# A new static order of the work items of four engines in a two-branch attention kernel

## The chip, the cores and the metric

The kernel runs on the 8 cores of one Trainium2 chip. Each core takes 2 of the 16 sequences and does all of the work on them; the cores exchange nothing. The metric is the device time of a launch in microseconds, that of the slowest core. The profile is one execution of its own, read on its slowest core (core 2). The engines are TensorE (PE), ScalarE (ACT), VectorE (DVE), GpSimd (POOL) and SyncE (SP), which issues the DMAs. All times below are in microseconds (us) unless ns is said.

## The reference

The input `x` has 16 sequences of 256 tokens of 128 features. It is normalised once (`xn`), goes through two branches, and the branches are multiplied.

```
xn = layernorm(x)
# branch s: causal attention inside a sequence, keys and values are xn itself
q = xn @ w_dec;  p = softmax(mask(q @ xn.T));  c = p @ xn
s = tanh(concat(xn, c) @ w_out.T + b_out)
# branch g: two layers, each on h = shift_token(x), which takes the upper half of the
# features from the token before
q, k, v = split(h @ wqkv)            # 8 heads of 64
q, k = rotary_xpos(l2norm(q) * q_scale, l2norm(k) * k_scale)
o = local_attention(q, k, v)         # windows of 64 tokens, and the window before
x = x + o @ wo
h = layernorm(shift_token(x)) * ln_g + ln_b
a, b = split(h @ w1 + b1);  x = x + (a * gelu(b)) @ w2 + b2
# the answer
out = x_in + s * silu(g)
```

## The kernel before

A core has 512 tokens, that is 4 tiles of 128 tokens (two to a sequence). With 2 layers there are 8 passes of a tile through a layer, numbered 0 to 7 (`n`): passes 0 to 3 are layer 0, passes 4 to 7 are layer 1 of the same tiles. All weights are loaded once and stay in SBUF. SP issues the loads at the start in a fixed order, later a small copy of the values for each pair of tiles (`v_mid`), and at the end the four stores.

A pass is cut into some 60 to 80 items. An item is one short Python function that issues some instructions of one engine, with its waits on semaphores ahead of them. These are the items that the text speaks of, by engine; `f(n)` is item `f` of pass `n`:

- PE: `x_transpose` (the tile's features to partitions), `q_project`, `k_project`, `v_project` (3 matmuls of 512 columns each, with the weights split in a high and a low part; lines 997 to 1005), `q_transpose` (L1040), `k_transpose` (L1048), `scores` (L1069 to L1086), `p_transpose_even` and `_odd` (L1095), `apply_values` (L1116, L1117), `o_transpose` (L1124), `output` (L1133), `shift` (L1151 to L1156), `norm_transpose` (L1169), `up` (three to a pass, L1185), `down` (L1194); for the other branch `dec_query`, `dec_tokens`, `dec_scores`, `dec_transpose`, `dec_context`, two of each; and 50 `keep_busy` matmuls on zeros (L964), which fill PE's waits at the start.
- ACT: `token_shift` (L559, L560), `k_square` and `q_square` (L570, L576), `k_ln` (L582), `k_invert` (L590), `q_ln` (L596), `q_invert` (L604), the copies out of PSUM `v_copy` (L612), `q_copy` (L619), `k_copy` (L627), `p_copy_even` and `_odd` (L646), `o_copy` (L653), `norm_copy` (L661); `exps_even` and `_odd` (4 activations each, L637), `gelu` (three to a pass, L674), `round_weights` (L547).
- DVE: `k_sums`, `q_sums`, `k_clip`, `q_clip` (L788 to L809), `q_rope` (L818, L819), `k_rope` (L827, L828), `max_even` and `_odd` (L835), `inverse_sums` (L843), `norm_values` (L850), `x_add` (L862), `ffn_stats` (L868, L750), `ffn_norm` (L753), `hidden` (three to a pass, L885), `ffn_add` (L894), `tables` (products of the rotation tables with a layer's scales, L743), `in_norm`, `hT_rest`, `half_answer`, `gated_sum`.
- POOL: `q_sum` (L482) and `k_sum` (L495) add the two halves of the rotation, `q_inverse` and `k_inverse` are four short operations each (a Newton step for 1/sqrt of the norms, L461 to L467), `q_norm` (L488) and `k_norm` (L501) multiply with the result, `inverse_std` (L444, L446) is 1/sqrt of a variance, `split_weights` (L454) the low part of a weight block, `add_b2` (L510).

How a pass hangs together: a projection goes to PSUM; ACT squares it, DVE sums and clips the squares and does the rotation, ACT takes logarithm and exponential for a first guess of the inverse root, POOL improves it, adds the rotation's halves and multiplies; PE transposes q, ACT copies it, PE transposes k in the same PSUM bank (so `k_transpose(n)` waits for `q_copy(n)`), ACT copies k, and `scores(n)` starts. Maxima (DVE), exponentials (ACT), transposes (PE), copies (ACT), `apply_values` (PE), division (DVE), transpose, copy, `output`, `x_add`, and then the feed-forward half. `apply_values(n)` also waits for `k_copy(n+1)`, because it writes to the PSUM bank that the q and k transposes of the next pass have used. Most buffers in SBUF are double, most PSUM banks are single.

ACT holds one set of activation functions at a time. `k_ln`, `k_invert`, `q_ln`, `q_invert`, `exps` need one set, `gelu`, `tanh`, `silu_tanh` another; `with_tables` (line 522) puts a table load (L525) ahead of an item where the set changes in the order written. Copies and squares belong to either.

What comes first on an engine is set by hand: the table `ORDER` (line 50) gives every item of every function a number, 1 to 628 over all four engines, and each engine issues its items in the order of their numbers:

```python
def in_order(steps):

    every = [(ORDER[name][item], name, item) for name in steps for item in range(len(ORDER[name]))]
    return [(steps[name], item) for _, name, item in sorted(every)]
```

The numbers are seen by nothing else; the waits stand in the functions and are the same in any order. An engine goes through its list strictly in turn: an item whose input is late holds all that stand behind it on its engine.

Of the kernel before, what the change touches and what calls it, by code (L numbers as in the profile page):

```python
# [58 lines left out]
        "dec_scores": [98, 176],
        "dec_transpose": [117, 194],  # L60
        "q_transpose": [119, 159, 207, 259, 343, 398, 474, 512],
        "dec_context": [127, 210],
        "k_transpose": [134, 173, 220, 283, 360, 406, 482, 520],
# [1271 lines left out]
```

## Time and profile before

| | us |
|---|---|
| median of 3 runs | 121.51 (121.49 to 121.52) |
| the profiled execution | 122.14 |
| its span on core 2, the slowest | 120.4 |
| spans of the other cores | 118.9 to 119.7 |

The span is from the first to the last instruction of a core; 1.74 us of the profiled execution lie around it. The mean granted clock of TensorE is 1.0 of full speed on all cores, 0.999 on core 3.

| engine, core 2 | busy us | share of the span | instructions |
|---|---|---|---|
| PE matmul | 106.3 | 88% | 1134 |
| PE weight load (beside the matmuls) | 86.9 | 72% | 1134 |
| ACT | 93.7 | 78% | 251 |
| DVE | 83.0 | 69% | 229 |
| POOL | 66.6 | 55% | 136 |

A row of a timeline has the start in us from the span's start, the duration, the engine, the line of the kernel, the operation, what is written and read, and in brackets how long the engine was idle before it and which event ended that. PE's operations are pipelined: an item of four transposes lasts about 0.6 us but PE's queue moves on after 0.44.

### The profile page before, as it was taken

To read this page: it belongs to the slowest core of one execution; us is meant where nothing else is said; L and a number is where in the kernel's file an instruction comes from. 1 tells how busy PE (TensorE), PEld (TensorE's weight loads), DVE (VectorE), ACT (ScalarE), POOL (GpSimd) and SP (SyncE) were. 2 spreads that over 40 slices of the span, in tenths; PEclk is the share of its full clock that TensorE was granted. 3 is DMA by queue.
4 is the path that set the end of the run, shared out by engine and by line. 5 is a ranking of instruction groups with operands and counts; after the bars stand their busy time and mean duration, and the time that the engine had idled before them with its cause. 6 is when DMAs were issued, how large, how long until landed. Compare 5 with 4: busy or idle time off the path is not lost.

```text
span 120.4 us, 3324 instructions; the slowest of 8 cores (118.9 to 120.4 us)
## 1 busy us (share of the span) xinstructions
PE 106.3 (88%) x1134; PEld 86.9 (72%) x1134; DVE 83.0 (69%) x229; ACT 93.7 (78%) x251; POOL 66.6 (55%) x136
## 2 busy tenths in 40 slices
PE   6948999899997899899899999998989899899790
PEld 4625868578697689598678778877767778689570
DVE  1448999986597864589858935978694056474673
ACT  4137679869999799649989999979959989793450
POOL 0500988988874899654782893486398200341200
PEclk9999999999999999999999999999999999999999
DMA  4689986400000000300000030000000003000001
GB/s 64 165 254 342 308 273 172 111 3 0 5 3 0 5 0 0 89 5 0 0 0 3 19 77 0 5 0 0 0 5 0 0 5 89 3 5 25 21 1 44
DMA packets 3744, 6.33 MB, mean 53 GB/s; under 512 B 542, under 2 KB 1694, under 8 KB 3728
## 3 DMA queue, kind: packets, MB, share of 16 engines
q1 hardware_dynamic: 3728, 6.12, 18.4%
q8 instruction: 9, 0.15, 0.5%
q14 instruction: 7, 0.06, 0.2%
HBM read 4.79 MB, written 0.26 MB: 42 GB/s over the span
## 4 chain that ended last, share of the span: by engine, by line
PE 44%; POOL 16%; DVE 12%; ACT 10%; issue 9%; DMA 6%; SPq 1%; DVEq 1%; POOLq 1%; ACTq 0%
DMA wqkv_sb<-in_wqkv 6%; PE psum L1185 5%; PE psum L1095 5%; PE psum L1133 4%; PE psum L1116 4%; POOL qa L488 3%; PE psum L1124 2%; PE psum L1048 2%; PE psum L997 2%; PE psum L1040 2%; POOL qa L482 2%; POOL ka L495 2%; POOL rstd L446 2%; PE psum L1081 2%; PE psum L1005 2%
## 5 line engine op out<-in xcount | busy, mean ns | idle before, releaser
L637 ACT ACTIVATE prob<-psum,nmax 128x128 f32<-128x128 f32 x64 | 17.7, 380 | 1.6 <-DVE nmax L835 1.4
L1185 PE MATMUL psum<-hnT,w_sb 128*114 128x128 f32 (+1 forms) x96 | 14.5, 281 | 0.4 <-DVE hidT L885 0.2
L525 ACT ACT_TABLE_LOAD x10 | 12.8, 1283 | 0.9 <-PEq L1328 0.7
L997 PE MATMUL psum<-wqkv_hi,hT_hi 128*128 128x512 f32 x24 | 11.5, 479 | 2.2 <-issue 1.8
L1185 PEld LDWEIGHTS psum<-hnT,w_sb 128*114 128x114 f32 (+1 forms) x96 | 11.8, 177 | 1.9 <-issue 0.8
L495 POOL TENSOR_TENSOR ka<-ka,kb 128x512 f32<-128x512 f32 x8 | 10.2, 1275 | 4.6 <-DVE kb L828 4.6
L444 POOL TENSOR_SCALAR var_eps<-mean_var 128x1 f32<-128x1 f32 x12 | 2.8, 234 | 17.9 <-DVE mean_var L750 17.7
L482 POOL TENSOR_TENSOR qa<-qa,qb 128x512 f32<-128x512 f32 x8 | 10.2, 1274 | 3.8 <-DVE qb L819 3.8
L835 DVE TENSOR_REDUCE nmax<-psum 128x4 f32<-128x512 f32 x16 | 10.4, 684 | 2.2 <-PE psum L1086 2.2
L885 DVE SCALAR_TENSOR_TENSOR hidT<-psum,b_sb,gl 114x128 f32<-114x128 f32 (+1 forms) x24 | 8.1, 348 | 4.8 <-ACT gl L674 4.5
L674 ACT ACTIVATE gl<-psum,b_sb 114x128 f32<-114x128 f32 (+1 forms) x24 | 8.5, 366 | 3.1 <-PE psum L1185 2.3
L646 ACT ACTIVATE pT<-psum 128x512 f32<-128x512 f32 x16 | 9.3, 613 | 0.5 <-PE psum L1095 0.5
L1095 PE MATMUL psum<-ident,prob 128*128 128x128 f32 x64 | 9.5, 276 | 0.2 <-ACT prob L637 0.2
L1002 PE MATMUL psum<-wqkv_lo,hT_hi 128*128 128x512 f32 x24 | 9.6, 399 | 0.0
L964 PE MATMUL psum<-warm 128*128 128x256 bf16 x50 | 8.3, 319 | 1.2 <-DVE warm L729 1.2
L1117 PE MATMUL psum<-v_sb,pT 128*64 128x65 f32 x128 | 9.2, 225 | 0.0
L1133 PE MATMUL psum<-wo_sb,oT 128*128 128x128 f32 x64 | 8.7, 279 | 0.2 <-ACT oT L653 0.2
L501 POOL TENSOR_TENSOR ka<-ka,k_rnorm 128x512 f32<-128x512 f32 x8 | 8.3, 1043 | 0.7
L488 POOL TENSOR_TENSOR qa<-qa,q_rnorm 128x512 f32<-128x512 f32 x8 | 8.3, 1043 | 0.7
L454 POOL TENSOR_TENSOR wqkv_lo<-wqkv_sb,wqkv_hi 128x512 fp32r<-128x512 f32 x4 | 5.1, 1276 | 6.3 <-ACT wqkv_hi L547 6.3
L1095 PEld LDWEIGHTS psum<-ident,prob 128*128 128x128 f32 x64 | 7.3, 141 | 1.7 <-ACT prob L637 0.9
L1005 PE MATMUL psum<-wqkv_hi,hT_lo 128*128 128x512 f32 x21 | 8.4, 400 | 0.0
(132 smaller groups left out, 314.6 us busy)
## 6 DMA issues: line engine op xcount, KB each, us to landing
wqkv_sb<-in_wqkv SPq DMA_DIRECT2D x6, 256.0 KB, 10.8
v_mid<-v_sb SPq DMA_DIRECT2D x8, 130.0 KB, 2.3
w_sb<-in_w SPq DMA_DIRECT2D x1, 682.0 KB
wo_sb<-in_wo SPq DMA_DIRECT2D x1, 512.0 KB, 10.1
late_sb<-in_late SPq DMA_DIRECT2D x1, 450.5 KB, 9.6
decode_sb<-in_decode SPq DMA_DIRECT2D x1, 448.0 KB, 7.9
rotate_sb<-in_rotate SPq DMA_DIRECT2D x1, 384.0 KB, 7.1
w_sb<-in_w SPq DMA_DIRECT2D x1, 342.0 KB
```

Of the source, the lines that this page charges most:

```text
L482: pool.tensor_tensor(qa[:, n % 2], qa[:, n % 2], qb[:, n % 2], ALU.add).then_inc(q_summed, 1)
L488: pool.tensor_tensor(heads(qa[:, n % 2]), heads(qa[:, n % 2]), q_rnorm[:, n % NT, :].unsqueeze(2).broadcast_to([P, HEADS, DH]), ALU.mult). ...
L495: pool.tensor_tensor(ka[:, n % 2], ka[:, n % 2], kb[:, n % 2], ALU.add).then_inc(k_summed, 1)
L525: act.preload_act_table_set(name)
L637: ins = act.activation(prob[:, n % 2, e, j * P:(j + 1) * P], S[e][:, j * P:(j + 1) * P], ACT.Exp, bias=nmax[:, n % 2, e, j:j + 1])
L835: dve.tensor_reduce(nmax[:, n % 2, e, :], S[e].rearrange("p (j k) -> p j k", j=4), AXX, ALU.max, negate=True).then_inc(nmax_ready, 1)
L997: pe.matmul(bank, hi, wqkv_hi[:, l, i], start=True, stop=False)
L1002: last = pe.matmul(bank, hi, wqkv_lo[:, l, i], start=False, stop=n == 0)
L1005: last = pe.matmul(bank, lo, wqkv_hi[:, l, i], start=False, stop=True)
L1095: ins = pe.transpose(S[e][:, c * P:(c + 1) * P], prob[:, n % 2, e, c * P:(c + 1) * P], ident[:])
L1133: ins = pe.matmul(O[:, 0:D], oT[:, n % 2, c, :], wo_sb[:, l, c, :], start=c == 0, stop=c == NCH - 1)
L1185: ins = pe.matmul(bank[0:H, cols], w1_sb[:, l, f], hnT[:, n % 2], start=True, stop=True)
```

## The change

Every item keeps its instructions, its operands and its waits. Only the numbers in `ORDER` are new, and by them the order of the items within each engine's list. The numbers were found with other assumed durations of POOL's short operations. The number of table loads on ACT stays at ten. The diff, cut to the functions that the text speaks of:

```diff
 ORDER = {
-        "k_project": [56, 104, 140, 196, 288, 340, 412, 471],
-        "q_project": [47, 82, 122, 156, 302, 353, 418, 469],
-        "v_project": [77, 108, 164, 254, 321, 365, 446, 504],
-        "scores": [145, 183, 227, 313, 376, 433, 492, 536],
-        "apply_values": [189, 241, 293, 371, 429, 496, 524, 558],
-        "output": [212, 268, 330, 392, 457, 517, 541, 581],
-        "shift": [223, 278, 339, 403, 466, 545, 553, 587],
-        "norm_transpose": [240, 292, 352, 417, 489, 557, 580, 600],
-        "up": [248, 262, 266, 296, 297, 309, 357, 362, 387, 422, 426, 443, 522, 526, 531, 563, 568, 577, 585, 593,
-        601, 604, 608, 610],
-        "q_square": [52, 102, 133, 186, 307, 359, 428, 473],
-        "q_copy": [130, 165, 211, 269, 350, 402, 478, 516],
-        "k_copy": [139, 178, 224, 286, 364, 424, 486, 523],
-        "exps_odd": [160, 202, 249, 342, 408, 468, 508, 547],
-        "o_copy": [209, 261, 311, 388, 445, 513, 537, 576],
-        "norm_copy": [243, 294, 354, 419, 501, 559, 583, 602],
-        "tables": [48, 49, 228, 233],
-        "q_rope": [58, 110, 147, 208, 312, 368, 442, 479],
-        "k_sum": [115, 141, 167, 258, 300, 394, 432, 498],
-        "k_inverse": [109, 158, 197, 242, 327, 375, 437, 510],
-        "q_inverse": [99, 150, 187, 235, 333, 373, 461, 494],
-        "q_norm": [103, 153, 191, 246, 338, 389, 467, 506],
-        "k_norm": [126, 162, 203, 273, 347, 399, 444, 514],
-        "add_b2": [251, 308, 355, 405, 465, 562, 565, 588],
-        "k_ln": [91, 146, 179, 234, 320, 372, 427, 499],
-        "k_invert": [96, 148, 182, 239, 322, 374, 430, 500],
+        "k_project": [50, 101, 140, 198, 286, 337, 414, 463],
+        "q_project": [48, 76, 121, 156, 290, 342, 417, 466],
+        "v_project": [84, 106, 164, 253, 302, 372, 430, 501],
+        "scores": [146, 182, 230, 312, 380, 441, 490, 536],
+        "apply_values": [188, 240, 296, 369, 421, 493, 524, 561],
+        "output": [213, 266, 333, 398, 456, 516, 545, 578],
+        "shift": [223, 275, 341, 404, 468, 541, 559, 584],
+        "norm_transpose": [239, 294, 356, 420, 507, 558, 585, 599],
+        "up": [246, 251, 264, 300, 305, 309, 363, 366, 376, 424, 426, 437, 522, 526, 531, 562, 567, 576, 590, 592,
+        602, 604, 607, 610],
+        "q_square": [52, 90, 137, 191, 297, 348, 434, 469],
+        "q_copy": [124, 167, 214, 276, 350, 405, 477, 515],
+        "k_copy": [141, 178, 225, 287, 365, 416, 485, 523],
+        "exps_odd": [159, 203, 247, 339, 399, 465, 506, 548],
+        "o_copy": [208, 262, 328, 391, 438, 512, 537, 575],
+        "norm_copy": [241, 298, 360, 422, 517, 560, 588, 601],
+        "tables": [49, 51, 176, 229],
+        "q_rope": [58, 108, 143, 206, 299, 359, 440, 475],
+        "k_sum": [117, 158, 195, 258, 301, 371, 427, 509],
+        "k_inverse": [102, 149, 204, 248, 329, 397, 453, 502],
+        "q_inverse": [95, 142, 185, 236, 334, 379, 460, 492],
+        "q_norm": [107, 153, 190, 244, 340, 385, 467, 496],
+        "k_norm": [126, 163, 209, 277, 352, 401, 473, 514],
+        "add_b2": [274, 288, 345, 406, 470, 554, 556, 595],
+        "k_ln": [89, 144, 180, 234, 322, 390, 447, 497],
+        "k_invert": [96, 145, 186, 237, 325, 394, 449, 498],
...
```

Written out as the order of an engine's list, the moves that the text speaks of are these ("a | b" is a ahead of b):

- POOL. Before: `q_norm(0) | k_inverse(0) | k_sum(0)`; after: `k_inverse(0) | q_norm(0) | k_sum(0)`. Before: `q_sum(1) | k_sum(1) | q_inverse(1) | q_norm(1) | k_inverse(1) | k_norm(1)`; after: `q_sum(1) | q_inverse(1) | k_inverse(1) | q_norm(1) | k_sum(1) | k_norm(1)`. `add_b2(2)` goes from behind `k_norm(4)` to ahead of `inverse_std(6)` and `k_norm(4)`. Before: `k_sum(6) | k_inverse(6) | k_norm(6) | q_sum(6) | q_inverse(6) | add_b2(4) | q_norm(6)`; after: `k_sum(6) | q_sum(6) | k_inverse(6) | q_inverse(6) | q_norm(6) | add_b2(4) | k_norm(6)`.
- PE. `q_project(4)` and `v_project(4)` go from behind `up(4)` and `down(1)` to behind `k_project(4)` and `up(3)` (item numbers of `up` count three to a pass here: items 3 to 5 are pass 1); `o_transpose(2)` from ahead of `scores(3)` to behind `down(1)`; `k_project(5)` from behind to ahead of `shift(2)`, `q_project(5)` to right behind it. `up` item 8 goes from behind `o_transpose(3)` to ahead of `scores(4)`, `down(2)` and `q_transpose(5)` from behind to ahead of `output(3)`, `p_transpose(4)` to ahead of `k_transpose(5)`. Before: `up` items 9, 10 `| apply_values(4)`; after: `apply_values(4) |` them. Both projections of pass 7 go ahead of `shift(4)`; `norm_transpose(4)` from ahead of `scores(6)` to behind `v_project(7)`; `shift(7)` ahead of `norm_transpose(6)`.
- ACT. `round_weights(5)` from behind `k_ln(3)` to behind `o_copy(1)`; `o_copy(2)` from ahead of `gelu` item 5 to behind the table load and the four items `k_ln(4)` to `q_invert(4)`; `k_ln(5)` and `k_invert(5)` from ahead of `gelu` item 6 to behind item 8, around `o_copy(3)`; `exps_odd(4)` from behind `token_shift(6)` to right behind `exps_even(4)`; `p_copy_odd(4)` and `k_copy(5)` ahead of `k_square(6)`; `q_square(6)` from ahead of `gelu` item 9 to behind item 10; `norm_copy(4)` from ahead of `exps_even(6)` to ahead of `p_copy_even(6)`.
- DVE. `tables(2)` from behind `ffn_stats(0)` to behind `q_clip(2)`; `dec_add(0)` to behind `q_rope(2)`; `q_rope(4)` ahead of `hidden` item 3; `q_rope(5)` ahead of `k_rope(5)`; `q_rope(6)` behind `hidden` item 10 as before, `k_sums(6)` and `k_clip(6)` now between.
- The filler matmuls `keep_busy` are dealt out anew: 17 instead of 19 ahead of `x_transpose(0)`.

## Rows read from the trace of the kernel before

**Rows 1.** The page's head and its chain of waits, by engine
```profile
span 120.4 us, 3324 instructions; the slowest of 8 cores (118.9 to 120.4 us)
...
PE 44%; POOL 16%; DVE 12%; ACT 10%; issue 9%; DMA 6%; SPq 1%; DVEq 1%; POOLq 1%; ACTq 0%
```

**Rows 2.** Busy time by engine, 16 to 113 us, with granted clock
```profile
16.00:113.00 97.00, 90.00 (x1038) 75.25 (x1039) 69.62 (x181) 83.02 (x223) 61.25 (x123) 1.00 0.10 25
```

**Rows 3.** Timeline of PE, 30 to 77 us: start, us, instruction, [idle before, releaser]
```profile
30.74 0.41 PE L1069 MATMUL psum<-win_mask,ident_bf 64*64 64x512 bf16 x4 [0.26 <-issue]
...
39.07 0.41 PE L1069 MATMUL psum<-win_mask,ident_bf 64*64 64x512 bf16 x4 [0.65 <-ACT kT L627]
...
49.72 0.47 PE L997 MATMUL psum<-wqkv_hi,hT_hi 128*128 128x512 f32 x1 [0.30 <-ACT hT_hi L560]
...
60.62 0.63 PE L1040 MATMUL psum<-ident,qa 128*128 128x128 f32 x4 [0.21 <-POOL qa L488]
...
76.16 0.24 PE L1116 MATMUL psum<-v_sb,pT 128*64 128x65 f32 x1
```

**Rows 4.** Timeline of POOL, 23 to 63 us
```profile
23.21 1.28 POOL L495 TENSOR_TENSOR ka<-ka,kb 128x512 f32<-128x512 f32 x1
24.45 0.21 POOL L461 TENSOR_TENSOR newton<-q_ssq_c,q_guess 128x8 f32<-128x8 f32 x1
...
25.30 0.20 POOL L467 TENSOR_TENSOR q_rnorm<-newton,q_guess 128x8 f32<-128x8 f32 x1
25.64 1.04 POOL L488 TENSOR_TENSOR qa<-qa,q_rnorm 128x512 f32<-128x512 f32 x1
...
27.84 1.04 POOL L501 TENSOR_TENSOR ka<-ka,k_rnorm 128x512 f32<-128x512 f32 x1
...
39.55 0.74 POOL L446 TENSOR_TENSOR rstd<-var_eps,minus_half 128x1 f32<-128x1 f32 x1
...
61.40 1.04 POOL L501 TENSOR_TENSOR ka<-ka,k_rnorm 128x512 f32<-128x512 f32 x1
```

**Rows 5.** Groups by line: busy us, mean ns | idle before, releaser
```profile
L525 ACT ACT_TABLE_LOAD x10 | 12.8, 1283 | 0.9 <-PEq L1328 0.7
...
L446 POOL TENSOR_TENSOR rstd<-var_eps,minus_half 128x1 f32<-128x1 f32 x12 | 7.0, 584 | 1.0
```

**Rows 6.** Timeline of ACT, 54 to 77 us
```profile
54.48 0.59 ACT L653 ACTIVATE oT<-psum 128x512 f32<-128x512 f32 x1
...
65.49 1.28 ACT L525 ACT_TABLE_LOAD   x1
66.79 0.62 ACT L674 ACTIVATE gl<-psum,b_sb 114x128 f32<-114x128 f32 x2
...
72.26 1.14 ACT L637 ACTIVATE prob<-psum,nmax 128x128 f32<-128x128 f32 x4
...
75.31 0.60 ACT L627 ACTIVATE kT<-psum 128x512 f32<-128x512 f32 x1
...
75.88 0.60 ACT L576 ACTIVATE q_sq<-psum 128x512 f32<-128x512 f32 x1
```

**Rows 7.** Timeline of POOL, DVE, PE and ACT, 79 to 96 us
```profile
79.18 1.04 POOL L501 TENSOR_TENSOR ka<-ka,k_rnorm 128x512 f32<-128x512 f32 x1
79.42 0.68 DVE L819 TENSOR_TENSOR qb<-psum,rope_l 128x512 f32<-128x512 f32 x1
...
86.37 0.66 PE L1048 MATMUL psum<-ident,ka 128*128 128x128 f32 x4
...
89.81 0.44 ACT L661 ACTIVATE hnT<-psum,late_sb 128x128 f32<-128x128 f32 x1
...
95.70 0.24 PE L1116 MATMUL psum<-v_sb,pT 128*64 128x65 f32 x1 [0.45 <-ACT kT L627]
```

**Rows 8.** Timeline of PE, the first filler matmuls
```profile
1.18 3.87 PE L964 MATMUL psum<-warm 128*128 128x256 bf16 x19 [1.18 <-DVE warm L729]
...
5.46 1.36 PE L964 MATMUL psum<-warm 128*128 128x256 bf16 x11
```

More of the change, by code:

```diff
@@ L59 @@
[L59 to L63, printed above, removed]
-        "scores": [145, 183, 227, 313, 376, 433, 492, 536],
-        "p_transpose_even": [161, 200, 250, 345, 409, 477, 509, 548],
-        "p_transpose_odd": [169, 218, 256, 349, 415, 480, 515, 552],
-        "apply_values": [189, 241, 293, 371, 429, 496, 524, 558],
@@ new lines @@
+        "q_project": [48, 76, 121, 156, 290, 342, 417, 466],
+        "dec_tokens": [66, 152],
+        "dec_query": [64, 131],
+        "v_project": [84, 106, 164, 253, 302, 372, 430, 501],
+        "dec_scores": [93, 177],
+        "dec_transpose": [116, 194],
+        "q_transpose": [118, 160, 210, 260, 346, 393, 472, 511],
+        "dec_context": [125, 207],
+        "k_transpose": [136, 173, 221, 283, 361, 410, 481, 519],
+        "scores": [146, 182, 230, 312, 380, 441, 490, 536],
+        "p_transpose_even": [161, 201, 249, 349, 400, 476, 508, 549],
@@ new lines @@
+        "p_transpose_odd": [168, 217, 255, 351, 407, 478, 513, 553],
+        "apply_values": [188, 240, 296, 369, 421, 493, 524, 561],
[4 more added lines that the diff above has]
+        602, 604, 607, 610],
+        "down": [271, 317, 389, 445, 539, 587, 613, 617],
@@ new lines @@
+        "keep_busy_late": [566, 621, 622, 624],
+        "round_weights": [31, 38, 54, 228, 232, 265],
+        "token_shift": [25, 43, 97, 114, 282, 332, 408, 458],
+        "k_square": [61, 109, 147, 216, 292, 344, 419, 474],
+        "dxw_copy": [75, 165],
+        "q_square": [52, 90, 137, 191, 297, 348, 434, 469],
+        "dq_copy": [68, 148],
+        "dec_masks": [70],
+        "v_copy": [94, 133, 183, 279, 306, 377, 450, 532],
+        "win_masks": [122],
+        "dec_exps": [104, 187],
@@ new lines @@
+        "norm_copy": [241, 298, 360, 422, 517, 560, 588, 601],
+        "gelu": [257, 259, 268, 303, 310, 314, 370, 373, 382, 429, 432, 442, 525, 530, 535, 568, 571, 580, 596, 603,
+        606, 609, 612, 615],
+        "silu_tanh": [564, 593, 619, 626],
+        "in_stats": [10, 21, 71, 77],
+        "in_norm": [19, 33, 88, 103],
+        "hT_rest": [36, 53, 105, 139, 285, 336, 412, 462],
+        "tables": [49, 51, 176, 229],
+        "k_rope": [91, 129, 157, 245, 295, 367, 423, 491],
+        "k_sums": [65, 119, 166, 220, 308, 375, 433, 487],
@@ new lines @@
+        "k_clip": [85, 127, 171, 224, 319, 387, 439, 494],
+        "q_sums": [69, 123, 162, 202, 318, 355, 446, 483],
+        "dec_bias": [80, 172],
+        "q_clip": [79, 128, 175, 211, 321, 358, 448, 486],
+        "q_rope": [58, 108, 143, 206, 299, 359, 440, 475],
+        "dec_max": [100, 184],
+        "dec_inverse": [138, 196],
+        "dec_add": [150, 212],
+        "max_even": [151, 189, 238, 326, 388, 452, 495, 540],
+        "max_odd": [154, 192, 242, 331, 392, 459, 499, 542],
+        "x_add": [218, 273, 338, 402, 464, 520, 550, 583],
@@ new lines @@
+        "ffn_stats": [226, 281, 343, 409, 471, 547, 569, 586],
+        "ffn_norm": [235, 289, 353, 418, 504, 555, 579, 597],
+        "hidden": [261, 263, 270, 304, 313, 316, 374, 383, 384, 431, 436, 443, 528, 533, 538, 572, 581, 582, 598,
+        605, 608, 611, 614, 616],
+        "ffn_add": [278, 324, 396, 451, 544, 591, 618, 623],
+        "half_answer": [546, 594, 620, 627],
+        "gated_sum": [574, 600, 625, 628],
+        "inverse_std": [14, 24, 78, 87, 231, 284, 347, 413, 479, 551, 573, 589],
```

71 lines of the change are left out of this document (16 added, 55 removed).

## The prediction

> **What bounds the kernel now.** I read the page's head and its chain of waits first [rows 1], then the window from 16 to 113 us, in which everything past the loading happens [rows 2], then the timelines of the engines. The chain is spread over TensorE (PE, 44%), POOL (16%), DVE (12%) and ACT (10%): no engine alone sets the end. But PE is busy for 90.0 of the 97.0 us of that window, and no matmul is added or removed, so a reorder can win at most the other 7.0 us. They lie in many small idle stretches ahead of PE's items, each with the step that ended it: `scores` at 30.74, 39.07, `k_project` at 49.72, `q_transpose` at 60.62 and others [rows 3]. So the question is by how much PE's queue comes earlier at fixed places. I call that the lead, and walk from place to place in the new order with the durations of the rows. An item starts when the item ahead of it on its engine has gone and its inputs are there; back to back, each engine keeps the pace of the rows.
>
> **The change part by part.**
>
> *16 to 38 us: lead 0.35.* POOL is full here. Today `k_sum(1)` (1.28) comes ahead of `q_inverse(1)`, and each norm starts right behind the factor it waits for: `q_norm(1)` 0.14 after the last step of `q_inverse(1)` ended (25.50 to 25.64), `k_norm(1)` likewise [rows 4]. In the new order `k_inverse(1)` stands between `q_inverse(1)` and `q_norm(1)`, and `k_sum(1)` between `q_norm(1)` and `k_norm(1)`. Back to back, POOL's steps overlap by 0.04, so each of the two starts comes up to 0.18 earlier, and `k_norm(1)` ends at about 28.57 instead of 28.88 (27.84 + 1.04). `k_transpose(1)` and `k_copy(1)` follow it, and `scores(1)` starts near 30.3 instead of 30.74, its 0.26 idle gone [rows 3]. In the same stretch `q_norm(0)` goes behind `k_inverse(0)` and comes 1.05 later (24.45 to 25.50 is one such inverse); `k_norm(0)` ends where it ended, and `k_transpose(0)` waits for that one. `dec_add(0)` goes behind `q_rope(2)` and is ready about when `dec_tokens(1)` wants it. I cost both at nothing, behind `q_project(2)` and `scores(0)` on PE; if that cover is gone, each costs up to 0.3.
>
> *38 to 50 us: lead 0.55.* `tables(2)` is moved from just behind `ffn_stats(0)` to an idle stretch of DVE some 9 us earlier. Beside it and `tables(3)` the `rstd` of tile 0 took 0.74, where its group's mean is 0.584 [rows 4, 5]; with half of the neighbours gone I take back 0.15 (both ends: 0 and the 0.3 for its two operations). The Trainium skill, SBUF — State Buffer, section "SBUF: two separate sides", says that a VectorE operation with two SBUF inputs and a GpSimd one exclude each other for a whole instruction; by that rule the whole 0.3 would be won, and the sum would be 0.15 better. The row shows a stretch of 0.16, not a block for a whole operation, and I go by it. `round_weights(5)` (0.62) is moved from here to behind `o_copy(1)`, where it delays `gelu(2)` by nothing, because that waits for `up(2)`. `k_project(4)` starts at 49.17 instead of 49.72.
>
> *50 to 62 us: lead 0.2.* `q_project(4)` and `v_project(4)`, 0.69 each, come before work that waits, and `k_project(5)` before `shift(2)`; they fill PE's waits, as that of 0.21 before `q_transpose(4)` [rows 3]. Against it: `o_copy(2)`, done at 55.07 today [rows 6], now stands behind a table load and four small activations that wait for `q_clip(4)`, and ends at 57.4; `output(2)` starts at 57.6, where it started before, and its lead of 0.6 is used up there. The projections give it back (0.8 at `q_transpose(4)`), but `k_transpose(4)` then waits for POOL: `k_norm(4)` ends at 62.26 instead of 62.44 [rows 4], since `add_b2(2)` (0.41) was put ahead of it.
>
> *62 to 76 us: lead 1.1.* This is where most is won. `k_ln(5)` and `k_invert(5)` leave the place ahead of the third switch of activation tables, and `k_square(5)` follows an earlier `k_project(5)`, so the load starts at 63.76 instead of 65.49 and `gelu(6)` at 65.07 instead of 66.79 [rows 6]. `up(8)` and `down(2)` can then run around `scores(4)`. The next load goes ahead of `o_copy(3)`; `o_copy(3)` ends at 69.0 and `output(3)` waits 0.1. `exps_odd(4)` comes before `q_copy(5)` and `token_shift(6)`, at 70.04 instead of 72.26, both `p_copy` follow, and `k_copy(5)` starts at 73.05 instead of 75.31. `apply_values(4)`, which waited for it at 76.16 [rows 3], starts at 74.0. `up(9)` and `up(10)` (1.0 us of PE) now come behind it: 2.15 - 1.0 = 1.1.
>
> The Trainium skill, ScalarE: Activation LUTs, section "What ACT_TABLE_LOAD costs", gives a switch as 1.28 us of load and 1.38 of drain. Here the load takes 1.283 on the mean and `gelu(6)` starts 0.02 behind the end of one (65.49 + 1.28 to 66.79) [rows 5, 6]; there is no drain, and the row decides. By the page `output(2)` and `output(3)`, whose copies now stand behind a load, would come 1.4 later (E below).
>
> *76 to 88 us: lead 1.35.* Tile 6 becomes one string. `q_square(6)`, at 75.88 today, goes behind the table load, `gelu(9)` and `gelu(10)` and ends at 77.1; `q_rope(6)` ends at 78.8 instead of 80.10. On POOL `q_sum(6)` (1.27), `k_inverse(6)`, `q_inverse(6)` (1.05 each), `q_norm(6)` (1.04) and `add_b2(4)` (0.41) now come before `k_norm(6)`, which was done at 80.22: with starts between, 5.9 behind `q_rope(6)`, so 84.7. `k_transpose(6)` starts at 85.0 instead of 86.37 [rows 7].
>
> *88 us to the end: lead 1.25, kept.* `norm_copy(4)` (0.44) goes from 89.81 to just ahead of the two `p_copy(6)` and `k_copy(7)`: costs 0.1 to 0.15. `norm_transpose(4)` no longer stands ahead of `scores(6)`. `apply_values(6)`, which waited 0.45 for `k_copy(7)` at 95.70 [rows 7], starts at 94.45. Behind it the order changes only beside the chain (`ffn_stats(6)` later, `shift(7)` ahead of `norm_transpose(6)`, neither of them ahead of what the chain waits for), so the end comes 1.25 earlier.
>
> *0 to 16 us.* Filler matmuls are dealt out anew around the first transposes and `dec_query(0)` goes forward; the second weight block's landing, then `q_rope` and `in_norm(2)`, set the pace. Between 0.2 earlier and 0.3 later; I take 0.
>
> Sum: span 120.4 - 1.25 = 119.15, the profiled execution 122.14 - 1.25 = 120.9, and the median of the runs, 0.63 below that execution, 121.51 - 1.25 = 120.26, rounded to 120.3. Each of the seven places carries an error of some 0.2; added as independent that is 0.5, so 119.7 to 120.8 if the walk holds.
>
> **The rivals.**
>
> *A. The string of tile 6 decides (slower).* From `apply_values(4)` on, the new order needs: 2.15 to the end of `up(10)`, 0.9 to the end of `q_square(6)`, 1.75 on DVE to the end of `q_rope(6)`, 5.9 on POOL, 0.3 for `q_copy(6)`: 11.0 us to `k_transpose(6)`. Today it is 86.37 - 76.16 = 10.2 [rows 3, 7], because `k_norm(6)` and `q_square(6)` are done early. So the string costs 0.8 more, and everything hangs on `apply_values(4)` being early. If it starts later than 75.4 the change loses; if `exps_odd(4)` stays where it was, because `k_ln(5)` and the load reach ACT late, the end is 0.8 late less what is filled elsewhere: 122.0. For it: DVE, ACT and POOL have no slack along it. Against it: 1.4 us must vanish between 62 and 74.
>
> *B. Half of it is given back.* My walk leaves ACT under 0.2 idle between `exps_even(6)` and `k_copy(7)`, and `norm_copy(4)` in front of `k_copy(7)` costs its whole 0.44; with another 0.25 lost at `output(2)` or `k_norm(4)` the end is 0.55 to 0.6 earlier: 120.9. For it: both places are exact to a few tenths only.
>
> *C. No change.* What is filled in one place only moves the same wait to the next, as between 57 and 62, where 0.6 came and went: 121.5. Against it: today's waits have different releasers at each place.
>
> *D. The clock.* The first 19 fillers take 3.87 us and the next 11 take 1.36 [rows 8]: 0.20 and 0.12 each, the levels of 1.2 and 2.4 GHz, and the granted clock is 1.00 from there to 113 us [rows 2]. The new order stops the fillers after 17, at about 4.65, for `x_transpose(0)` at 5.3. If the clock were not up by then, the two first projections and `dec_tokens` would take double, 2.5 us more, of which 1 is waited out anyway: 121.5 - 1.25 + 1.5 = 121.8.
>
> *E. A load with a tail.* If ACT stood still behind each table load, both orders would pay at ten loads, but only the new one has two of PE's copies behind them: 1.4 late at `output(3)` against a lead of 1.25 gives 121.7. Rows 6 show no such pause.
>
> **How the numbers follow.** The walk 0.57; B 0.18; C 0.09; A 0.11; D 0.04; E 0.01. A measurement of this kernel tells a change from none at about 0.2%, 0.24 us. The walk and B are faster (0.75), C is the same (0.09), A, D and E are slower (0.16). The time is that of the walk, 120.3, its own range 119.7 to 120.8. For eight in ten I take 119.5 to 121.8: it holds the walk, B and C, and cuts off A and a walk that is too careful.
>
> **What would show it.** Right: `gelu(6)` near 65, `k_copy(5)` near 73, `apply_values(4)` near 74, `k_transpose(6)` near 85, `apply_values(6)` near 94.5, about 5.8 us of PE idle between 16 and 113. `output(2)` no earlier than before. Wrong: `apply_values(4)` after 75.4 (A); a wait of `k_copy(7)` on ACT's own queue (B); fillers of 0.20 us after 5 us (D).

## The result, and the profile after

The new order is a little faster. 20 launches of it have a median of 120.72 us (119.99 to 121.38), 20 of the kernel before, on the same chip, 121.52 (from 121.06); the ratio is 0.9924, with a 95% interval of 0.9902 to 0.9946. The forecast was 120.3. A launch more than 1.5% above the fastest of its kernel, or in which one half of the cores ran over 1% behind the other at a lower clock, is left out of the ratios, and counts of launches below leave it out too. The profiled execution took 121.16 with a span of 119.4 on core 2, against 122.14 and 120.4.

The page's head, the chain of waits and the cores of the changed kernel (span, mean granted clock of TensorE):

```profile
span 119.4 us, 3322 instructions; the slowest of 8 cores (117.3 to 119.4 us)
...
PE 54%; DVE 14%; ACT 11%; issue 8%; POOL 7%; DMA 3%; DVEq 1%; ACTq 0%; POOLq 0%
```

```profile
core 2: 119.4 us, clock 0.986
```

PE's share of the chain rose from 44% to 54% and POOL's fell from 16% to 7% [rows 1]: by this chain less of the path waits for POOL. But the cores lie 117.3 to 119.4, 2.1 apart where they lay 1.5 apart, and the slowest has a clock of 0.986. To see what happened, cut the program in two at an item that both kernels have at the same place, the first matmul of `dec_scores(0)` (L1225), and take the first instruction of the last `gated_sum` (L941) as its end. Timelines of PE and DVE, core 2, before and then after:

```profile
16.17 0.33 PE L1225 MATMUL psum<-dec_mask,ident_bf 128*128 128x384 bf16 x1
...
117.78 0.29 DVE L941 SCALAR_TENSOR_TENSOR gate<-gate,s_all 128x128 f32<-128x128 f32 x1
```

```profile
16.39 0.33 PE L1225 MATMUL psum<-dec_mask,ident_bf 128*128 128x384 bf16 x1
...
116.75 0.29 DVE L941 SCALAR_TENSOR_TENSOR gate<-gate,s_all 128x128 f32<-128x128 f32 x1
```

From mark to mark it is 101.61 before and 100.36 after, 1.25 less. I call this stretch the body. It is nearly the same on all cores of an execution: 101.51 to 101.65 before (median 101.61), 100.34 to 100.59 after (median 100.40). So the walk from 16 us on gave what it was to give. Ahead of the first mark the changed kernel is 0.22 later on this core, but that is not yet what the new order costs there. The first instruction that reads the input starts when its transfer has landed, and in this execution that was 0.49 later; DVE, core 2, before and then after:

```profile
3.26 0.29 DVE L758 BATCH_NORM_STATS2 stats<-x_in 128x6 f32<-128x128 f32 x1 [1.79 <-DMA x_in<-in_x]
```

```profile
3.75 0.29 DVE L758 BATCH_NORM_STATS2 stats<-x_in 128x6 f32<-128x128 f32 x1 [2.28 <-DMA x_in<-in_x]
```

From there to the first mark the two need 12.91 and 12.64. What the start costs has to be read from many cores and launches.

The places of the walk in the profile after, by engine:

```profile
30.49 0.41 PE L1069 MATMUL psum<-win_mask,ident_bf 64*64 64x512 bf16 x4
...
38.97 0.41 PE L1069 MATMUL psum<-win_mask,ident_bf 64*64 64x512 bf16 x4 [0.79 <-ACT kT L627]
...
49.30 0.48 PE L997 MATMUL psum<-wqkv_hi,hT_hi 128*128 128x512 f32 x1 [0.30 <-ACT hT_hi L560]
...
57.77 0.71 PE L1133 MATMUL psum<-wo_sb,oT 128*128 128x128 f32 x4 [0.34 <-ACT oT L653]
...
74.42 0.27 PE L1116 MATMUL psum<-v_sb,pT 128*64 128x65 f32 x1
...
85.40 0.44 PE L1048 MATMUL psum<-ident,ka 128*128 128x128 f32 x2
...
94.74 0.24 PE L1116 MATMUL psum<-v_sb,pT 128*64 128x65 f32 x1 [0.46 <-ACT kT L627]
```

```profile
63.07 0.24 ACT L596 ACTIVATE q_log<-q_ssq_c 128x8 f32<-128x8 f32 x1
...
63.46 0.58 ACT L627 ACTIVATE kT<-psum 128x512 f32<-128x512 f32 x1
64.05 1.28 ACT L525 ACT_TABLE_LOAD   x1
65.35 0.63 ACT L674 ACTIVATE gl<-psum,b_sb 114x128 f32<-114x128 f32 x2
...
73.42 0.60 ACT L627 ACTIVATE kT<-psum 128x512 f32<-128x512 f32 x1
```

```profile
39.32 0.57 POOL L446 TENSOR_TENSOR rstd<-var_eps,minus_half 128x1 f32<-128x1 f32 x1
...
61.54 1.04 POOL L501 TENSOR_TENSOR ka<-ka,k_rnorm 128x512 f32<-128x512 f32 x1
...
84.07 1.04 POOL L501 TENSOR_TENSOR ka<-ka,k_rnorm 128x512 f32<-128x512 f32 x1
```

Against the rows of before the reader takes off the 0.22 first. `scores(1)` leads by 30.74 - 30.49 + 0.22 = 0.47, `scores(2)` by 0.32, `k_project(4)` by 0.64, `output(2)` by 0.00, `apply_values(4)` by 1.96, `k_transpose(6)` by 1.19, `apply_values(6)` by 1.18 [rows 3, 7]. PE's busy time from 16 to 113 us went from 90.00 [rows 2] to

```profile
16.00:113.00 97.00, 91.17 (x1047) 76.79 (x1049) 70.34 (x183) 84.31 (x227) 61.40 (x123) 1.00 0.10 26
```

that is 5.83 idle where 7.0 were.

**A loss lies ahead of 16 us, in the clock.** PE of core 2 after, to be read beside rows 8:

```profile
1.18 3.68 PE L964 MATMUL psum<-warm 128*128 128x256 bf16 x17 [1.18 <-DVE warm L729]
5.80 0.33 PE L984 MATMUL psum<-ident,xn 128*128 128x128 f32 x1 [0.94 <-DVE xn L753]
5.96 1.15 PE L964 MATMUL psum<-warm 128*128 128x256 bf16 x9
8.19 0.45 PE L984 MATMUL psum<-ident,xn 128*128 128x128 f32 x1 [1.08 <-DVE hT_lo L779]
8.43 1.49 PE L964 MATMUL psum<-warm 128*128 128x256 bf16 x6
9.57 0.78 PE L997 MATMUL psum<-wqkv_hi,hT_hi 128*128 128x512 f32 x1
```

The clock was up at `x_transpose(0)`: 0.33 for it, and 9 fillers in 1.15, 0.13 each, the level of 2.4 GHz. It was down at `x_transpose(1)`, 2.4 later: 6 fillers in 1.49, 0.25 each, the level of 1.2 GHz. The windows (busy time of PE first, the granted clock third from the end) say the same:

```profile
7.00:8.00 1.00, 0.11 (x1) 0.00 (x0) 0.79 (x3) 0.54 (x2) 0.17 (x1) 1.00 0.91 341
8.00:9.00 1.00, 0.81 (x4) 0.65 (x5) 0.96 (x3) 0.87 (x3) 0.00 (x0) 0.50 1.04 355
...
10.00:11.00 1.00, 1.00 (x4) 0.71 (x3) 0.86 (x4) 0.00 (x0) 0.00 (x0) 0.50 0.85 315
```

PE stood idle for 0.94 and for 1.08 around its nine fillers, and after that the granted clock was 0.50 for some 3 us. In the kernel before this core had 0.26 and 0.54 there. Core 6 of the changed kernel's execution, with 0.66 and 1.09, kept its clock: its next six fillers took 0.14 each. The first projections ran at half pace, and `q_rope(0)` on DVE waited 0.96 for their square:

```profile
11.87 0.69 DVE L818 TENSOR_TENSOR qa<-psum,rope_l 128x512 f32<-128x512 f32 x1 [0.96 <-ACT q_sq L576]
```

It was no accident of the profiled execution. In 10 of the 20 launches some core had a mean granted clock of 0.986, mostly one alone, and not always the same; these launches have a median of 120.94. The ten others have 120.22. The medians of the spans of single cores are 119.1 (12 records at 0.986) and 118.0 (148 others), and a launch is as long as its slowest core. Not all of that 1.1 need be the clock, as an input that lands late makes a core late by itself.

### The profile page after: what moved, and what is told of

Its sections match the earlier page's. It is cut to its first block, busy times and chain, and to the rows that moved or that the text cites. A ratio compares the mean times of both kernels' runs of the same rounds, so it can differ in the third digit from the quotient of the medians.

```text
span 119.4 us, 3322 instructions; the slowest of 8 cores (117.3 to 119.4 us)
## 1 busy us (share of the span) xinstructions
PE 107.1 (90%) x1132; PEld 88.3 (74%) x1134; DVE 83.1 (70%) x229; ACT 93.7 (79%) x251; POOL 66.6 (56%) x136
## 4 chain that ended last, share of the span: by engine, by line
PE 54%; DVE 14%; ACT 11%; issue 8%; POOL 7%; DMA 3%; DVEq 1%; ACTq 0%; POOLq 0%
PE psum L1185 7%; PE psum L1116 6%; PE psum L1133 4%; PE psum L1095 4%; PE psum L997 3%; POOL rstd L446 3%; PE psum L1002 3%; PE psum L1124 3%; PE psum L1005 3%; DMA x_in<-in_x 3%; PE psum L1194 2%; ACT L525 2%; PE psum L1081 2%; PE psum L1048 2%; ACT pT L646 2%
## 5 line engine op out<-in xcount | busy, mean ns | idle before, releaser
L482 POOL TENSOR_TENSOR qa<-qa,qb 128x512 f32<-128x512 f32 x8 | 10.2, 1274 | 3.6 <-DVE qb L819 3.6
L964 PE MATMUL psum<-warm 128*128 128x256 bf16 x50 | 9.3, 338 | 1.2 <-DVE warm L729 1.2
L964 PEld LDWEIGHTS psum<-warm 128*128 128x128 bf16 x50 | 5.9, 123 | 3.5 <-DVE warm L729 1.2
L1133 PEld LDWEIGHTS psum<-wo_sb,oT 128*128 128x128 f32 x64 | 7.8, 192 | 0.8 <-ACT oT L653 0.5
```

Of the source, the lines that this page charges most:

```text
L964: pe.matmul(S_EVEN[:, 0:2 * P], warm[:, 0:P], warm[:, 0:2 * P], start=True, stop=True)
L1133: ins = pe.matmul(O[:, 0:D], oT[:, n % 2, c, :], wo_sb[:, l, c, :], start=c == 0, stop=c == NCH - 1)
```

## Experiments

Every kernel here differs from one of the two in numbers of `ORDER` only. The body is given as the median over the eight cores of its trace.

### The start

**before_again.** The kernel before, for the clocks of its launches (no edit).

> The kernel before, unchanged, for the granted clock of each core in each launch. In 11 of the 20 launches of the changed kernel some core has a mean granted clock of 0.986, and they take 120.72 to 121.38 us; the nine without take 119.99 to 120.93, mostly under 120.5. Theory 1 (the thinner fillers of the new order let TensorE's clock fall back in the first 12 us on a core whose input lands late): no core at 0.986 here, or in 1 or 2 launches of 10 at the most; 121.5 us. Theory 2 (any order suffers it, it belongs to the arrival of the data): about half of the launches have such a core here too; 121.5 us as well. In the trace, from dec_scores(0) to the last gated_sum: 101.6 us by both.

(The launches at 0.986 are 10, not 11; the eleventh, 120.93, had 0.995.) Measured: 121.37 us, ratio 1.0005 (0.9987 to 1.0023). Here, and in the launches of the kernel before beside it, no core had 0.986 by itself. This chip showed another thing: in 4 of 10 launches, and 9 of 32 of the kernel before, two neighbours among cores 0 to 3 had 0.98 to 0.99 together. That happens later, from 15 us to some 24, at a granted clock of 0.81 (last section). It must be kept apart from the first kind. Theory 2 does not hold: in 42 launches of the order before there was no single core at 0.986.

**fill_19_11**, **stats_back** and **fill_and_stats.**

```diff
-        "keep_busy": [..., 18, 20, 23, ..., 34, 35, 40, 41, 42, 44, 46, 47, ...
+        "keep_busy": [..., 18, 20, 20.2, 20.4, 23, ..., 34, 35, 35.2, 35.4, 40, 47, ...
```

```diff
-        "in_stats": [10, 21, 71, 77],
+        "in_stats": [10, 10.5, 71, 77],
```

> The changed kernel with as many fillers as before ahead of the first two x_transposes: 19 and 11 in place of 17 and 9; the four come from the six behind x_transpose(1). Nothing else moves. Theory 1 (the fillers hold the clock): no launch or hardly one with a core at 0.986, median 120.2 us, ratio to the kernel before 0.989. Theory 2 (the arrival of the data alone, fillers make no difference): 120.7 us, about half of the launches with such a core. Theory 3 (the later in_stats(1) of the new order, which puts x_transpose(1) 2.40 us behind x_transpose(0) where it was 2.07, opens the gap in which the clock falls): 120.7 us or a little less, launches with 0.986 remain. From dec_scores(0) to the end 100.35 us by all three.

> The changed kernel with in_stats(1) back right behind in_stats(0) on DVE, the fillers as in the changed kernel. x_transpose(1) should come 2.05 to 2.1 us behind x_transpose(0), not 2.40. Theory 3 (this gap lets the clock fall): hardly a launch with a core at 0.986, 120.2 us. Theory 1 (the number of fillers): launches with 0.986 stay, 120.5 to 120.7 us. Theory 2: 120.7 us. From dec_scores(0) to the end 100.35 us by all.

> Both: 19 and 11 fillers and in_stats(1) back. By theories 1 and 3 alike no launch with a core at 0.986 and 120.1 to 120.2 us, ratio to the kernel before 0.988 to 0.989; by theory 2 120.7 us. From dec_scores(0) to the end 100.35 us.

Measured on the chip of before_again: 120.78, 120.83 and 120.55 us, ratios 0.9955 (0.9932 to 0.9978), 0.9956 (0.9936 to 0.9975), 0.9946 (0.9924 to 0.9967). None of the three had a launch with one core alone at 0.986, but most of their launches had the pairs (7 of 11, 8 of 10, 7 of 9), with a median of 120.83. The eight launches without pairs have 120.33 (120.03 to 121.34; in the last one core ends at 119.6, and there is no trace of it), so the forecast of 120.1 to 120.2 was missed there too, by less. With `in_stats(1)` back `x_transpose(1)` did come 2.07 to 2.22 behind `x_transpose(0)` on the eight cores, not 2.40. So each of the two edits alone was free of single cores at 0.986, and by that count the two cannot be told apart (their traces tell more, behind fill_17_5); and as the changed kernel itself had not run on this chip, theory 4 was still open.

**after_again** and **before_thin_start**, the mirror:

```diff
-        "keep_busy": [..., 22, 23, 24, 27, ..., 37, 39, 40, 44, ...
+        "keep_busy": [..., 22, 27, ..., 37, 43.2, 43.4, 43.6, 43.8, 44, ...
-        "in_stats": [10, 14, 76, 79],
+        "in_stats": [10, 21.5, 76, 79],
```

> The changed kernel, unchanged, beside the runs of the start. In its first 20 launches single cores anywhere had a mean clock of 0.986; the variants with in_stats(1) back or 19 and 11 fillers had none of that kind in 88 to 96 core records each, only pairs among cores 0 to 3. Theory 1 or 3 (fillers or in_stats(1)): single cores at 0.986 in about half of the launches here, and the granted clock at 0.5 for some 3 us before 12 us on such a core. Theory 4 (the two kinds belong to the chip that the launch ran on, the order has no part in it): only pairs among cores 0 to 3 here too. Median over cores at full clock 118.0 us, launch 120.7 us by both.

> The mirror: the kernel before with the start of the changed one: 17 and 9 fillers ahead of the first two x_transposes (the four go behind x_transpose(1)) and in_stats(1) behind in_norm(0). From dec_scores(0) to the end it must stay at 101.6 us. Theory 1 or 3: single cores at 0.986 in some launches, and 121.6 to 121.9 us, 0.2 to 0.5 above the kernel before. Theory 4: 121.3 us, no difference, no single core at 0.986.

Measured, on one chip: the changed kernel 120.40 us, ratio 0.9935 (0.9911 to 0.9959), single cores at 0.986 in 2 of 8 launches (120.66 and 121.16, its two longest). The mirror 121.38 us, ratio 1.0018 (0.9998 to 1.0038), single cores at 0.986 in 2 of 12, at 122.08 and 122.14, its two longest again. The kernel before beside them: no core at 0.986 in 19 launches, none over 121.76. The bodies are 100.41 and 101.53. The new start brings such launches into the old kernel too, though fewer than half, and 2 of 12 against none of 19 is little by itself; its cost in the median, 0.2, is not settled by the interval, and the time is nearer to theory 4's 121.3 than to the 121.6 to 121.9 of theories 1 and 3. The changed kernel, too, had fewer such launches than the half that was expected, and 120.40 for 120.7.

**fill_17_5**, the dose:

```diff
-        "keep_busy": [..., 29, 30, 32, 34, 35, 40, ..., 60, 62, 72, ...
+        "keep_busy": [..., 29, 40, ..., 60, 62, 62.1, 62.2, 62.3, 62.4, 72, ...
```

> The changed kernel with still fewer fillers between the first two x_transposes: 5 instead of 9, the four moved behind k_project(0). With 9 single cores stood at 0.986 in 10 of 20 and 2 of 8 launches, with 11 (and 19 ahead) in none of 12, but on another chip. If the fillers decide (theory 1): single cores at 0.986 in most launches, often more than one core, and the launch at 120.9 to 121.4 us. If the chip decides (theory 4): no more such launches than with 9, 2 of 10 at the most, and 120.4 us. From dec_scores(0) to the end 100.4 us on a core at full clock behind 16 us.

Measured: 120.91 us, ratio 0.9959 (0.9939 to 0.9978), body 100.42. Cores at 0.986 in 8 of 9 launches, up to five of the eight at once; in 17 launches of the kernel before on this chip none. With fewer fillers there are more such launches, as theory 1 has it, and no more than 2 of 10, as theory 4 has it, is out. In the nine launches 22 cores are at 0.986, with a median span of 118.95; the 50 others have 118.0. The profiled execution, 122.11, is none of the nine; nor are two launches of 122.10 and 122.17. In each of the three a core with a mean clock of 0.997 ends at 120.3 or 120.4. The profile shows why. Cores 0 to 2 of it, and windows of core 1:

```profile
core 0: 120.2 us, clock 0.995
core 1: 118.6 us, clock 0.986
core 2: 117.9 us, clock 1.000
```

```profile
6.00:8.00 2.00, 0.63 (x4) 0.55 (x5) 1.58 (x5) 1.62 (x5) 0.34 (x1) 0.89 0.94 270
8.00:10.00 2.00, 2.00 (x9) 1.52 (x8) 1.96 (x7) 0.54 (x2) 0.00 (x0) 0.50 0.97 297
```

Core 1 is core 2 of the changed kernel again: up, then down to 0.50 for some 3 us. Core 0 shows a second loss, which the mean clock hardly tells. Its PE (the lines are shifted by one in this kernel):

```profile
5.88 1.27 PE L965 MATMUL psum<-warm 128*128 128x256 bf16 x5
...
8.26 1.48 PE L965 MATMUL psum<-warm 128*128 128x256 bf16 x6
```

0.25 for each filler: here the clock never rose to 2.4 GHz before the projections, though the windows to 16 us grant 1.00.

This second loss is in the changed kernel as well, unseen by its mean clock. Core 4 of its profiled execution, at 1.000:

```profile
5.95 2.13 PE L964 MATMUL psum<-warm 128*128 128x256 bf16 x9
...
8.31 1.49 PE L964 MATMUL psum<-warm 128*128 128x256 bf16 x6
9.45 0.69 PE L997 MATMUL psum<-wqkv_hi,hT_hi 128*128 128x512 f32 x1
```

The first matmul of the first projection tells the two levels apart on any core: it took 0.47 to 0.48 or 0.65 to 0.78. Counted over the traces of all the runs here, those of the body below included:

| fillers ahead of the first `x_transpose`, and of the second | traces | cores with 0.65 to 0.78 | of these, at a mean clock of 0.986 |
|---|---|---|---|
| 19 and 11 | 6 | 0 of 48 | |
| 17 and 9 | 7 | 11 of 56, in 5 traces | 2 |
| 17 and 5 | 1 | 4 of 8 | 1 |

So fillers matter, and a count at 0.986 misses most of these cores. It also settles in part what the runs above left open: stats_back, nine fillers with `in_stats(1)` back, has two of the 11 (cores 1 and 6, first projections at 9.24 and 9.19, those of the other cores at 8.11 to 8.49), and fill_19_11, with `in_stats(1)` late, has none. To put `in_stats(1)` back is not enough; 19 and 11 fillers were enough, in these six traces. What a core loses shows where cores of the same start got their input at the same time, with `x_transpose(0)` at 5.54 to 5.59: the first mark is at 15.09 to 15.15 on three cores of after_again, at 15.67 and 15.69 on cores 3 and 6 of after_62_76_old, whose clock had not risen, and at 16.10 on core 1 of after_tile6_old, whose clock fell. That is some 0.5 and 1.0, from three executions.

### The body, by stretches

**after_62_76_old** and **before_62_76_new.** The stretch between `k_transpose(4)` and `apply_values(4)`, undone in the one, done alone in the other, on all four engines. In lists of ACT, as the second changes it:

```diff
-k_copy4 q_ln5 q_invert5 k_ln5 k_invert5 (load) gelu6 gelu7 v_copy5 o_copy3 gelu8 (load) exps_even4 q_copy5 ...
+q_ln5 q_invert5 k_copy4 (load) gelu6 gelu7 v_copy5 gelu8 (load) k_ln5 o_copy3 k_invert5 exps_even4 exps_odd4 ...
```

> The changed kernel with the order of before between k_transpose(4) and apply_values(4) (about 62 to 76 us), all four engines. The forecast's own arithmetic (the lead of 62 us is 0.2; the new string of tile 6 needs 0.8 more than the old one behind apply_values(4)): apply_values(4) about 0.2 earlier than in the kernel before, k_transpose(6) 0.6 later, from dec_scores(0) to the end 102.2 us against 101.6 of before and 100.35 of the changed kernel. Rival (the string of tile 6 costs nothing by itself): 101.4 us.

> The kernel before with the new order between k_transpose(4) and apply_values(4) alone. By the forecast the stretch wins 0.9 by itself (lead 0.2 to 1.1), and nothing behind it takes that away: apply_values(4) 1.8 to 1.9 earlier, from dec_scores(0) to the end 100.7 us against 101.6. Rival (the old order of tile 6, made for a late apply_values(4), gives part of it back): 101.1 to 101.4 us.

Measured, one launch each: 121.80 and 122.57 us; bodies 101.65 and 102.86. Without the stretch the change wins nothing (101.61 before); the forecast was 102.2 and the rival's 101.4. Alone, the stretch loses 1.25: both theories miss, the sign too. Timeline of ACT in before_62_76_new, core 0, on which the first mark is at 14.90, so that 1.49 (16.39 - 14.90) is added to compare with the rows of after above:

```profile
63.40 0.21 ACT L596 ACTIVATE q_log<-q_ssq_c 128x8 f32<-128x8 f32 x1 [0.47 <-DVE q_ssq_c L809]
...
63.76 0.58 ACT L627 ACTIVATE kT<-psum 128x512 f32<-128x512 f32 x1
64.35 1.28 ACT L525 ACT_TABLE_LOAD   x1
```

`q_ln(5)` is at 64.89 on that scale, `k_copy(4)` at 65.25, the load at 65.84; in the changed kernel they stand at 63.07, 63.46 and 64.05, 1.8 earlier. The new stretch puts `q_ln(5)` ahead of `k_copy(4)`, and that is only good if the squares of tile 5 come early, which the stretch from 50 to 62 does.

PE in after_62_76_old, core 0, `apply_values(4)` and `k_transpose(6)`:

```profile
75.38 0.24 PE L1116 MATMUL psum<-v_sb,pT 128*64 128x65 f32 x1
...
85.97 0.63 PE L1048 MATMUL psum<-ident,ka 128*128 128x128 f32 x4
```

10.59 apart, where before had 10.21 [rows 3, 7]: the new string of tile 6 costs 0.38 more here, not the 0.8 of rival A.

**before_50_76_new.** The kernel before with the new order from 50 to 76 us. What is new against the last edit, in ACT's list:

```diff
-norm_copy1 gelu3 gelu4 q_square4 o_copy2 gelu5 ... exps_odd3 k_square5 q_copy4 norm_copy2 p_copy_even3 q_square5 p_copy_odd3
+q_square4 norm_copy1 gelu3 v_copy4 gelu4 gelu5 ... exps_odd3 k_square5 q_square5 q_copy4 p_copy_even3 p_copy_odd3 norm_copy2
```

> The kernel before with the new order from k_project(4) to apply_values(4) (about 50 to 76 us). With the new order from 62 us alone the kernel took 102.85 us from dec_scores(0) to the end, 1.25 more than before, because q_square(5) stood late (63.1 on the scale of before) and k_copy(4) waited behind q_ln(5) until 65.0. Theory (the two stretches are one: the earlier q_project(5) and q_square(5) of 50 to 62 are what the stretch behind needs): k_copy(4) at 63.3 to 63.7, apply_values(4) at 74.3 to 74.8 on that scale, 100.8 to 101.1 us to the end. Rival (the lead of the first 50 us is needed too): apply_values(4) after 75.4, 101.6 us or more.

**after_tile6_old.** The order of before between `apply_values(4)` and `k_transpose(6)`. Lists of DVE:

```diff
-k_rope6 inverse_sums4 norm_values4 hidden9 k_sums6 hidden10 k_clip6 q_rope6 hidden11 q_sums6 q_clip6 ...
+k_sums6 k_clip6 k_rope6 q_sums6 inverse_sums4 norm_values4 hidden9 hidden10 q_rope6 q_clip6 hidden11 ...
```

> The changed kernel with the order of before between apply_values(4) and k_transpose(6) (about 76 to 88 us). Forecast (the new order of tile 6 is good for 0.25, the lead goes from 1.1 to 1.35): 100.6 us from dec_scores(0) to the end against 100.35. Rival A's working (the old order needs less behind apply_values(4): 0.8 by the forecast, 0.37 by the run with the old stretch ahead of it): 99.6 to 100.0 us, faster than the changed kernel.

Measured: 121.78 and 121.59 us, bodies 101.69 and 101.11. In before_50_76_new `apply_values(4)` came as the theory said, at 73.62 + 1.18 = 74.80 on the scale of before (the first mark is at 14.99): the two stretches are one. And yet the body is that of before, which the theory did not expect; and the rival had it for a late `apply_values(4)`, which it was not. In after_tile6_old too both forecasts (100.6, and 99.6 to 100.0) are too low. PE of both kernels on core 0, `apply_values(4)` and `k_transpose(6)`; the first is before_50_76_new:

```profile
73.62 0.27 PE L1116 MATMUL psum<-v_sb,pT 128*64 128x65 f32 x1
...
85.28 0.66 PE L1048 MATMUL psum<-ident,ka 128*128 128x128 f32 x4
```

```profile
73.58 0.27 PE L1116 MATMUL psum<-v_sb,pT 128*64 128x65 f32 x1
...
85.26 0.65 PE L1048 MATMUL psum<-ident,ka 128*128 128x128 f32 x4
```

11.66 and 11.68: with an early `apply_values(4)` the old string is 1.5 longer than the 10.21 that it takes behind a late one, and 0.7 longer than the new one (85.40 - 74.42 = 10.98). What holds it is not isolated by a run, as the edit is on four engines; a wait that fits stands on DVE, after_tile6_old, core 0 (add 0.80 to compare with after):

```profile
75.75 0.68 DVE L802 TENSOR_REDUCE q_ssq<-q_sq 128x8 f32<-128x512 f32 x1
76.35 0.20 DVE L843 RECIPROCAL rden<-psum 128x8 f32<-128x8 f32 x1
```

and in the changed kernel, core 2:

```profile
75.75 0.20 DVE L843 RECIPROCAL rden<-psum 128x8 f32<-128x8 f32 x1
```

`inverse_sums(4)` waits in the old order behind the sums of tile 6, and with it `norm_values(4)`, `o_transpose(4)` (PE) and what follows: 77.15 against 75.75. The new tile 6 suits an early `apply_values(4)`.

**after_norm4_old.** `norm_transpose(4)`, `norm_copy(4)` and `ffn_norm(4)` back to their places of before, with three items of POOL. List of ACT:

```diff
-exps_even6 exps_odd6 o_copy5 q_copy7 norm_copy4 p_copy_even6 ...
+norm_copy4 exps_even6 exps_odd6 o_copy5 q_copy7 p_copy_even6 ...
```

> The changed kernel with norm_transpose(4) ahead of scores(6) and norm_copy(4) ahead of exps_even(6) as before, ffn_norm(4) on DVE and the three items k_sum(7), q_norm(7), k_inverse(7) on POOL with them. Forecast (norm_copy(4) ahead of k_copy(7) costs 0.1 to 0.15): 100.2 us from dec_scores(0) to the end. Rival B (ACT has no room there, its whole 0.44 is paid): 99.9 us. Second rival (ahead of exps_even(6) the same 0.44 delays the exponentials): 100.35 us or more.

Measured: 120.93 us, body 100.53, 0.13 more than 100.40. The second rival holds: with its company, the new place cost nothing, it was worth 0.13.

The bodies in one list, us: before 101.61; only 62 to 76 new 102.86; 50 to 76 new 101.69; all new but 62 to 76 101.65; all new but tile 6 101.11; all new but `norm_copy(4)` and its company 100.53; all new 100.40.

## Why the prediction was right or wrong

**The sum of the walk was right: 1.25 forecast, 1.25 measured on the profiled core, 1.21 between the medians over the cores.** So were most of its times, less the 0.22 of the start: `k_copy(5)` at 73.42 - 0.22 = 73.20 (forecast 73.05), `apply_values(4)` 74.20 (74.0), `gelu(6)` 65.13 (65.07), `k_norm(6)` done at 84.89 (84.7), `k_transpose(6)` 85.18 (85.0), PE idle 5.83 (5.8), and `output(2)` at 57.55, no earlier than before, as said.

**The step that failed is "0 to 16 us", taken as 0.** The launch is 0.46 above the forecast (120.72 against 120.26), more than the bounds of -0.2 to 0.3, and the ten launches without a core at 0.986 have 120.22. The 0.22 of the profiled core is no measure of it, as its input landed 0.49 later. What the runs showed in place of the 0 is projections at half pace on single cores, with 17 and 9 fillers ahead of the first two transposes for 19 and 11. Rival D had this cause, and the prediction gave it 0.04. D looked at the profiled core and at `x_transpose(0)`, where the clock was up; on core 2 it fell in the second gap. But D's own sign, fillers of 0.20 us after 5 us, is there on other cores: the nine behind `x_transpose(0)` took 0.20 to 0.24 each on cores 0, 1, 4 and 5 of the changed kernel. On three of these the clock rose ahead of the projections, on core 4 it did not. (In the kernel before, the eleven of core 0 took 0.19 each and then it was up.) The move of `in_stats(1)` behind `in_norm(0)`, which widens the second gap, the prediction passed over. D's price, 1.5, was too high: some 1.0 where the clock fell, 0.5 where it had not risen, 0.7 between the two halves of the launches. How often such a core comes is in no term of the sum: launches without one have 120.22, launches with one 120.94, and that their shares put the median at 120.72, inside the walk's own range, is luck.

**The walk's parts were not what they were called.** Each place was given a lead and the leads were added; the runs show that the three stretches from 50 to 88 us are one. The stretch of 62 to 76, "where most is won", by itself costs 1.25; with that of 50 to 62, which the walk had down as a loss of lead (0.55 to 0.2), it brings `apply_values(4)` forward by 1.4 and nothing at the end; the new tile 6, down for 0.25 (1.1 to 1.35), is what keeps it, and undoing it costs 0.71. The leads of PE's queue were measured right, but they do not say which move has earned them.

**q_transpose(4)** was to lead by 0.8 and led by 0.23 (at 60.61 on PE, behind `q_project(5)`, which went ahead of it). It did not matter: `k_transpose(4)` waited for `k_norm(4)`, whose lead was 61.40 - 61.54 + 0.22 = 0.08 [rows 4], 0.2 forecast.

**norm_copy(4)**: forecast as a cost of 0.1 to 0.15, measured, together with the items that moved with it, as a gain of 0.13: a sign missed. `k_copy(7)` still released `apply_values(6)` (0.46 idle after, 0.45 before), but nothing was late by it.

**tables(2)**: the `rstd` of tile 0 takes 0.57 now, 0.74 before [rows 4]; 0.17 came back, 0.15 was taken. The operation ahead of it takes 0.37 in both kernels, beside the products of `tables(3)` in the one that came after. The prediction worked out a gain of the whole 0.3 from the Trainium skill's rule (SBUF — State Buffer, "SBUF: two separate sides"), a hold of the shared port for a whole instruction. That much was not won; but as `tables(3)` still ran beside the first of the two operations, and one product lasts 0.23, a stretch of 0.17 does not decide against the rule itself.

**The rivals.** A: its arithmetic was 11.0 for the new string, 0.8 more than the old; the changed kernel took 10.98, and 0.38 more than the old was measured with the old stretch ahead. But 62 to 76 did come early, so A did not come about. The old string's 10.2 was no property of that string; behind an early `apply_values(4)` it took 11.66 and 11.68. B: its place, `norm_copy(4)`, did not give anything back, though the time it named, 120.9, is that of the launches with a core at 0.986, by another cause. C: "a wait filled moves to the next" is true of 50 to 76 alone (101.69), not of the whole. E: the load ends at 64.05 + 1.28 = 65.33 and `gelu(6)` starts at 65.35; no drain. The Trainium skill's figure of 1.38 us for one (ScalarE: Activation LUTs, "What ACT_TABLE_LOAD costs") does not agree with these rows.

What stays open: what part the later `in_stats(1)` has beside the fillers, and what exactly lets the clock fall on one core and not on the next. A single wait alone is not it: core 2 of the kernel before stands idle for 1.81 ahead of its first projection, from 7.77 on, and keeps its clock, for that projection's first matmul takes 0.47:

```profile
8.00:9.00 1.00, 0.00 (x0) 0.00 (x0) 0.00 (x0) 0.14 (x1) 0.00 (x0) 1.00 0.81 255
```

A version that is faster than both was not found: the ratios of the variants with a mended start (0.9946 to 0.9956) come from a chip on which pairs of cores lost clock for another reason, and their intervals overlap that of the change.

## What to carry to other kernels

Filler work has two jobs: to bring TensorE's clock up, and to hold it until real work is dense. Look at this on every core, for the slowest core is the launch, and by the durations of equal matmuls: of 15 cores that began their projections at half pace, three showed it in a mean clock of 0.986. A chain of leads predicted the sum of this reorder well; what a stretch of it is worth showed only when that stretch was undone or done alone. An order that suits a late item can be 1.5 us longer behind an early one, so half of a reorder can be worse than none.
